# A two-layer attention and mixture-of-experts kernel: scores of tiles 2 to 7 with two heads per pass and the mask in the other 80 rows

## The chip, the cores and the metric

One core of one Trainium2 chip runs the whole program in one launch. The metric is device microseconds of that core, from start to end of the execution; less is better. Times of one profiled execution (its span, and rows of its trace) are in microseconds from the start of the span unless marked ns.

## What is computed

x is 8 sequences (called tiles here) of 128 tokens by 128 features; ctx is 8 by 77 keys by 128. Four steps add to x one after the other, all in float32 inputs and outputs. The reference, cut to what matters:

```python
# step a: attention with 16 heads of 8, masked keys at -1e15
q, k, v = split_heads(layernorm(x) @ Wq + bq), split_heads(ctx @ Wk + bk), split_heads(ctx @ Wv + bv)
scores = einsum('bhqd,bhkd->bhqk', q, k) / sqrt(8)
scores = where(mask, -1e15, scores)
x = x + merge(softmax(scores) @ v) @ Wo + bo
# step b: 8 experts, top 2 of a softmax router, on layernorm(x)
for e in range(8):
    a, b = split(h @ W1[e].T + b1[e])
    out = out + (a * sigmoid(b) @ Wo.T + bo) * comb[..., e:e + 1]
# step c: attention with 16 heads of 64 over the same ctx, gated by tanh(gate)
# step d: 16 small experts (silu(h@g) * (h@u)) @ d, top 2, and a shared one
```

## The kernel before

Work goes tile by tile (t = 0 to 7), each a block of 128 tokens on 128 partitions. Five instruction queues run side by side: `pe` (TensorE), `dve` (VectorE), `act` (ScalarE), `pool` (GpSimd) and `sp` (SyncE, which issues nearly all transfers). Each queue is built from generators, one per step and tile, whose pieces `weave` sorts by the due times in the table `AT`; the table sets only the order on each queue, semaphores do the rest. In step a every tile goes through `scores_a` (TensorE scores of three head groups, `GROUPS` = heads 0 to 3, 4 to 9, 10 to 15; VectorE maximum and subtraction, ScalarE exponential), then `step_a`: ten transpositions of the probabilities, ten value passes into the heads' bank (line 1593), the transposition of the result, the output product, and a last transposition (line 1610) that hands the tile to the experts of step b. Between these, TensorE works off 58 `fill` pieces: products of weights and context that later steps need, 32 of them for the keys of step c (three passes of 320 columns), and 20 for its values (three passes of 512), whose results go to a scratch tensor in HBM through a double buffer `vws`.

Scores need no head-by-head work because the keys of all heads stand side by side as blocks with zeros elsewhere. Tiles 0 and 1 take the queries as they are (128 rows) against `kbd`, blocks that GpSimd fills (line 815). Tiles 2 to 7 (`TS` = 2) use single-pass float32r with the value split in a high and a low part: 32 rows (four heads of 8) three times over (high x high, low x high, high x low) make 96 rows. For it the parts of keys and queries go out to `k_dram` and `q_dram` (lines 669, 679) and come back in the new partitions as `k_stack` and `q_stack` (lines 673, 683); GpSimd multiplies `k_stack` by a head mask into `keys_apart` (line 809), twice a tile. A pass serves at most four heads, so `pieces` cuts the groups into one, two and two passes. The mask is added ahead of them by a bfloat16 pass of the identity against `maskneg` (line 1564), one per group.

The values come the other way: VectorE adds the bias into `v_rows` (line 1145), laid out key, tile, head, and `values` (line 661) moves pieces of nine floats into the blocks `vbd` with 12 transfers.

Other names that the steps below touch: GpSimd's `setup` clears `vbd` and takes the inverse roots for the first normalisation (tiles 0 and 1 at line 761, the others at 764); `first_normed` and the transpositions after it give the queries `q_hi` (ScalarE, line 923) and `q_lo` (VectorE, line 1168); `experts` and `gated` are the expert products and their gating in step b; `normed` is a normalisation's last operation (line 1231); line 1201 is the maximum over keys in steps a and c; line 1445 makes a tile's result.

Of the kernel before, what the change touches and what calls it, by code (L numbers as in the profile page):

```python
# [44 lines left out]
TS = 2  # L45
NS, NQ = (B - TS) * KP, (B - TS) * S


def pieces(h0, h1):

    cuts = sorted({h0, h1} | {h for h in range(h0, h1) if h % 4 == 0})
    return list(zip(cuts, cuts[1:]))
# [18 lines left out]
    ),  # L71
    "act.experts_in": (
        (30.48, 31.04, 39.41, 46.20, 48.28, 54.35, 58.49, 64.30,),
    ),
    "act.fill": (
        (10.99, 13.64, 16.04, 16.56, 20.62, 21.14, 24.47, 24.99, 28.19, 28.71, 31.60, 33.20, 35.11, 37.27, 38.50,
         39.97, 41.43, 42.77, 44.06, 45.39, 47.93, 49.87, 52.65, 53.81, 56.19, 57.75, 61.12, 63.59, 65.90, 68.25,
         72.19, 74.92, 80.92, 83.08, 87.09, 89.78,),
    ),
    "act.keys_high": (  # L80
        (7.11,),
    ),
    "act.out_weights": (
        (14.17,),
        (14.39,),
# [7 lines left out]
        (17.07,),  # L93
        (18.45,),
        (18.87,),
        (22.93,),
    ),
    "act.step_a": (
# [8 lines left out]
    ),  # L107
    "act.step_b": (
# [4 lines left out]
    ),  # L113
    "act.step_c": (
# [8 lines left out]
    ),  # L123
# [1695 lines left out]
```

## Time and profile before

| | us |
|---|---|
| median of 3 runs | 268.32 (266.48 to 269.45) |
| the profiled execution | 269.24 |
| its span | 267.4 |
| mean granted TensorE clock | 0.981 |
| TensorE busy (matmuls) | 250.6, 94% |
| VectorE busy | 210.8, 79% |
| ScalarE busy | 153.0, 57% |
| GpSimd busy | 149.1, 56% |
| bytes moved by DMA | 24.69 MB in 39,611 packets |

The span is that of the profiled execution and 1.8 us shorter than its time. "Busy" counts the instructions' own durations; matmuls are pipelined and their ends are modelled, so the start-to-start distance of neighbours is the better measure of what one costs.

### The profile page before, as it was taken

To read this page: it belongs to the slowest core of one execution; us is meant where nothing else is said; L and a number is where in the kernel's file an instruction comes from. 1 tells how busy PE (TensorE), PEld (TensorE's weight loads), DVE (VectorE), ACT (ScalarE), POOL (GpSimd) and SP (SyncE) were. 2 spreads that over 40 slices of the span, in tenths; PEclk is the share of its full clock that TensorE was granted. 3 is DMA by queue.
4 is the path that set the end of the run, shared out by engine and by line. 5 is a ranking of instruction groups with operands and counts; after the bars stand their busy time and mean duration, and the time that the engine had idled before them with its cause. 6 is when DMAs were issued, how large, how long until landed. Compare 5 with 4: busy or idle time off the path is not lost.

```text
span 267.4 us, 5132 instructions
## 1 busy us (share of the span) xinstructions
PE 250.6 (94%) x1576; PEld 211.0 (79%) x1576; DVE 210.8 (79%) x659; ACT 153.0 (57%) x394; POOL 149.1 (56%) x159
## 2 busy tenths in 40 slices
PE   8889896999999999999998899889999999999985
PEld 5656895999888888887786686568888998988884
DVE  4898334796586559799999889999999999867840
ACT  3468533496475537867666666463666647455441
POOL 3865086499650007799878687345346566333330
PEclk9999779799999999999999999999999999999999
DMA  7975778222586476900000000003353300000000
GB/s 190 376 174 37 164 277 199 85 68 92 157 214 151 107 177 197 330 1 4 0 0 4 0 1 0 2 1 98 114 175 110 98 0 2 12 11 22 10 10 22
DMA packets 39611, 24.69 MB, mean 92 GB/s; under 512 B 12496, under 2 KB 35872, under 8 KB 39456
## 3 DMA queue, kind: packets, MB, share of 16 engines
q1 hardware_dynamic: 38864, 24.09, 32.6%
q10 hardware_dynamic: 720, 0.27, 0.4%
q8 instruction: 13, 0.21, 0.3%
q14 instruction: 14, 0.11, 0.1%
HBM read 16.94 MB, written 7.05 MB: 90 GB/s over the span
## 4 chain that ended last, share of the span: by engine, by line
PE 66%; DVE 10%; SPq 9%; issue 7%; DMA 4%; ACT 2%; POOL 1%; DVEq 0%; ACTq 0%
PE bank L1459 10%; PE bank L1461 9%; PE bank L1460 9%; PE bank L1697 7%; PE bank L1760 6%; PE bank L1593 6%; SPq L661 5%; PE bank L1671 5%; PE bank L1686 3%; PE bank L1581 3%; PE bank L1713 3%; SPq L651 3%; DMA wide_s<-rsh_in 2%; DVE ub L1329 2%; PE bank L1566 1%
## 5 line engine op out<-in xcount | busy, mean ns | idle before, releaser
L1201 DVE TENSOR_REDUCE mx<-bank 128x6 f32<-128x462 f32 (+1 forms) x48 | 27.5, 577 | 4.0 <-PE bank L1566 3.7
L1459 PE MATMUL bank<-w_hi,lhs_hi 128*128 128x512 f32 x64 | 28.3, 442 | 2.1 <-DVE ub L1329 2.1
L1329 DVE SCALAR_TENSOR_TENSOR ub<-th,bank 128x256 f32<-128x256 f32 x64 | 25.5, 411 | 4.2 <-ACT th L1013 3.9
L1013 ACT ACTIVATE th<-bank 128x256 f32<-128x256 f32 x64 | 23.6, 380 | 7.7 <-PE bank L1461 7.4
L858 POOL TENSOR_TENSOR p<-p,rinv 128x1232 f32<-128x1232 f32 x8 | 18.3, 2282 | 17.2 <-DVE rinv L1371 17.2
L753 POOL TENSOR_TENSOR scale<-var,root 128x1 f32<-128x1 f32 x24 | 13.3, 557 | 25.3 <-DVE var L1220 25.2
L1460 PE MATMUL bank<-w_lo,lhs_hi 128*128 128x512 f32 x64 | 25.3, 396 | 0.0
L1461 PE MATMUL bank<-w_hi,lhs_lo 128*128 128x512 f32 x64 | 25.3, 395 | 0.0
L869 POOL TENSOR_TENSOR inter<-z,comb 128x512 f32<-128x512 f32 x16 | 16.7, 1046 | 11.7 <-DVE comb L1437 9.2
L1593 PEld LDWEIGHTS bank<-vbd,pt 128*128 128x128 f32 x160 | 20.9, 205 | 1.2 <-issue 0.9
L1593 PE MATMUL bank<-vbd,pt 128*128 128x27 f32 (+1 forms) x160 | 20.5, 275 | 0.8 <-DMA vbd<-v_rows 0.8
L1697 PEld LDWEIGHTS bank<-vw,pt 128*128 128x128 f32 x160 | 19.5, 192 | 1.6 <-issue 1.2
L1023 ACT ACTIVATE us<-ub,comb 128x256 f32<-128x256 f32 x32 | 16.1, 508 | 7.8 <-DVE ub L1329 7.5
L1697 PE MATMUL bank<-vw,pt 128*128 128x128 f32 x160 | 20.3, 275 | 0.0
L1058 ACT ACTIVATE pt<-bank 128x512 f32<-128x512 f32 (+1 forms) x24 | 11.9, 526 | 13.8 <-PE bank L1686 13.7
L1671 PE MATMUL bank<-b_all,xn_t 128*128 128x462 f32 (+1 forms) x48 | 19.0, 513 | 0.5 <-DVE p L1358 0.5
L809 POOL TENSOR_TENSOR keys_apart<-k_stack,hmask_s 96x616 fp32r<-96x616 f32 x12 | 14.4, 1223 | 6.9 <-PE bank L1566 5.7
L1760 PE MATMUL bank<-down_s,pt 128*128 128x128 f32 x144 | 17.5, 276 | 0.7 <-ACT pt L1088 0.7
L1760 PEld LDWEIGHTS bank<-down_s,pt 128*128 128x128 f32 x144 | 16.9, 192 | 1.3 <-ACT pt L1088 1.0
L981 ACT ACTIVATE p<-p 128x462 f32<-128x462 f32 (+1 forms) x24 | 13.2, 550 | 7.7 <-DVE p L1243 7.5
L839 POOL TENSOR_TENSOR part<-ub,comb 128x1024 f32<-128x1024 f32 x8 | 15.2, 1896 | 4.3 <-issue 4.3
L1459 PE MATMUL bank<-wide_hi,lhs_hi 128*128 128x512 f32 (+1 forms) x40 | 16.8, 420 | 0.0
(191 smaller groups left out, 746.6 us busy)
## 6 DMA issues: line engine op xcount, KB each, us to landing
vw<-vw_scratch SPq DMA_DIRECT2D x8, 640.0 KB, 4.2
vw_scratch<-vws SPq DMA_DIRECT2D x8, 320.0 KB, 3.1
w_s<-w1t_in SPq DMA_DIRECT2D x8, 256.0 KB, 3.3
w_last<-w1last_in SPq DMA_DIRECT2D x8, 256.0 KB, 4.2
q_stack<-q_scratch SPq DMA_DIRECT2D x3, 384.0 KB, 6.6
vw_scratch<-vws SPq DMA_DIRECT2D x4, 256.0 KB, 3.8
wide_s<-gu_in SPq DMA_DIRECT2D x1, 1024.0 KB, 4.9
vw_scratch<-vws SPq DMA_DIRECT2D x4, 192.0 KB, 3.2
```

The costliest lines, as they stand in the source:

```text
L858: ps.tensor_tensor(keys_of(t), keys_of(t), rinv[:, t % 2, :].unsqueeze(2).broadcast_to([128, H, K]), ALU.mult).then_inc(c_norm, 1)
L869: ps.tensor_tensor(inter[:, t % 2, half * 512:(half + 1) * 512].rearrange("p (e f) -> p e f", f=F1), z2[:, half, :].rearrange("p (e f) -> ...
L1013: ac.activation(th[:, e % 4, :], bank[e % 4][:, F0:2 * F0], ACT.Tanh, scale=0.5).then_inc(b_tanh, 1)
L1201: ve.tensor_reduce(mx[:, t % 2, h0:h1], src[:, 0:(h1 - h0) * K].rearrange("p (h k) -> p h k", k=K), AX.X, ALU.max).then_inc(done, 1)
L1329: ve.scalar_tensor_tensor(out=ub[:, e, :], in0=th[:, e % 4, :], scalar=1.0, in1=bank[e % 4][:, 0:F0], op0=ALU.add, op1=ALU.mult).then_inc( ...
L1459: te.matmul(dst, a_hi_, b_hi_, start=True, stop=False)
L1460: te.matmul(dst, a_hi_, b_lo_, start=False, stop=False)
L1461: return te.matmul(dst, a_lo_, b_hi_, start=False, stop=True)
L1593: last = te.matmul(bank[HEADS_BANK][:, (half * HH + h0) * OW:(half * HH + h1) * OW], pt[:, t % 2, half * PC // 2 + c, :], vbd[:, t, half, ...
L1671: te.matmul(bank[g][:, 0:(h1 - h0) * K], tokens(xn_t, t), b_all[:, t, h0 * K:h1 * K], start=True, stop=True).then_inc(c_scores, 1)
L1697: last = te.matmul(bank[Y_C][:, 0:D], pt[:, t % 2, j, :], vw[:, t % 2, j, :], start=(j == 0), stop=(j == PC - 1))
L1760: last = te.matmul(bank[Y_D][:, 0:D], it[:, t % 2, j, :], down_s[:, j, :], start=(j == 0), stop=(j == IC - 1))
```

## The change

Scores of tiles 2 to 7 take two heads in a pass of 128 rows: 48 for the split parts (16 rows three times) and 80 for the mask. In the mask's rows the stationary operand is the transposed mask of the tile times -1e15 (`mask_f`, one row per key), and the moving one is an identity of 77 columns, once per head, written once by one transfer from `eye_r`. The bfloat16 passes are gone; a tile has eight passes of 154 columns in three groups. The key blocks are filled by transfers straight from `k_dram` (two a tile, every second row), into zeros that GpSimd writes once (`apart`); `q_stack` is loaded per tile as well (queries and mask rows), so both are double-buffered over tiles and `stacks(t)` runs six times. Parts of the queries go to scratch in two cuts of three tiles. Heads are reordered on the host so that rows of a pair are regular. `v_rows` and `vbd` are laid out with tile innermost, so each of the 12 transfers moves 576 contiguous bytes a row; VectorE's two value adds become four. VectorE prepares `eye_r` and `mask_f`. All tables of due times are new.

```diff
@@ sync queue @@
-                        sp.dma_start(vbd[row:row + n, :, :, c, at:at + OW].rearrange("p t a o -> p (t a) o"),
-                                     src[:, :, h, :]).then_inc(v_diag, 16)
+                        sp.dma_start(vbd[row:row + n, c, h - WINDOW[c][0], :, :],
+                                     v_rows[key:key + n, h, :, :]).then_inc(v_diag, 16)
...
+            def scratch():
+                yield
+                sp.wait_ge(mask_done, 1)
+                sp.dma_start(keys_apart[KR:KR + MR, :, :].bitcast(f32).rearrange("p s (h k) -> p (s h) k", k=K),
+                             eye_r[:, :].bitcast(f32).unsqueeze(1).broadcast_to([MR, 2 * H, K])).then_inc(stacked[0], 16)
                 sp.wait_ge(k_high, 1)
+                sp.dma_start(k_dram[0], k_hi[:, :].bitcast(f32)).then_inc(k_put, 16)
+                sp.dma_start(k_dram[2], k_hi[:, :].bitcast(f32)).then_inc(k_put, 16)
                 sp.wait_ge(k_low, 1)
...
+                sp.dma_start(k_dram[1], k_lo[:, :].bitcast(f32)).then_inc(k_put, 16)
+                for i in (1, 2):
...
+                    sp.wait_ge(q_high, i)
+                    sp.dma_start(q_dram[0, :, cut], q_hi[:, cut].bitcast(f32)).then_inc(q_put[i - 1], 16)
+                    sp.dma_start(q_dram[1, :, cut], q_hi[:, cut].bitcast(f32)).then_inc(q_put[i - 1], 16)
+                    sp.wait_ge(q_low, i)
+                    sp.dma_start(q_dram[2, :, cut], q_lo[:, cut].bitcast(f32)).then_inc(q_put[i - 1], 16)
+
+            def stacks(t):
+                yield
+                n = t - TS
+                if t == TS:
+                    sp.wait_ge(k_put, 48)
+                    sp.wait_ge(mask_done, 2)
+                    sp.wait_ge(apart_init, 2)
+                sp.wait_ge(q_put[t >= XGROUPS[1][1]], 48)
+                if t >= TS + 2:
+                    sp.wait_ge(a_scores, (t - 1) * 3)
+                for h in range(2):
+                    sp.dma_start(keys_apart[h:KR:2, t % 2, :].bitcast(f32).rearrange("p (g h k) -> p g h k", h=2, k=K)[:, :, h, :],
+                                 k_dram[:, :, n * KP:n * KP + K].rearrange("n (r h g) c -> h (n r) g c", h=2, g=HH)[h]
+                                 ).then_inc(stacked[t % 2], 16)
+                sp.dma_start(q_stack[0:KR, t % 2, :, :].bitcast(f32),
+                             q_dram[:, :, n * S:(n + 1) * S].rearrange("n (q g) c -> (n q) g c", g=HH)
+                             ).then_inc(stacked[t % 2], 16)
+                sp.dma_start(q_stack[KR:KR + MR, t % 2, :, :].bitcast(f32),
+                             mask_f[:, n * S:(n + 1) * S].bitcast(f32).unsqueeze(1).broadcast_to([MR, HH, S])
+                             ).then_inc(stacked[t % 2], 16)
@@ GpSimd @@
+            def apart():
+                for i in range(2):
+                    yield
+                    if i == 0:
+                        pool.wait_ge(scale8_done, 1)
+                    ps.tensor_scalar(keys_apart[0:KR, i, :], root[0:KR, 0:1].broadcast_to([KR, HK]), 0.0, None,
+                                     ALU.mult).then_inc(apart_init, 1)
...
-                    for g in (0, 2):
-                        ps.tensor_tensor(
-                            stacked_keys(t)[:, g * 4 * K:(g + 2) * 4 * K].rearrange("p (g h k) -> p g h k", g=2, k=K),
@@ VectorE @@
+                    for a in range(2):
+                        ve.tensor_tensor(v_rows[:, :, 8 * i + a:8 * i + 8:2, 0:HD].rearrange("p h t d -> p t h d"),
+                                         bank[4 + i][0:KP, :].rearrange("p (t a h d) -> p t a h d", a=2, h=HH, d=HD)[:, :, a],
...
+                ve.tensor_copy(eye_r[:, :], id_s[0:MR, 0, 0:K]).then_inc(mask_done, 1)
+                yield
+                loaded(dve, "maskt")
+                ve.tensor_scalar(mask_f[:, :], mask_u[:, :], MASKED, None, ALU.mult).then_inc(mask_done, 1)
@@ TensorE, scores of tiles 2 to 7 @@
-                        pe.wait_ge(a_kbd, blocks(t) + min(g + 1, 2))
-                        te.matmul(by_key, idb[:, :], masked, start=True, stop=False)
-                        for a, b in pieces(h0, h1):
-                            last = te.matmul(dst[:, (a - h0) * K:(b - h0) * K], q_stack[:, a // 4, (t - TS) * S:(t - TS + 1) * S],
-                                             stacked_keys(t)[:, a * K:b * K], start=False, stop=(b == h1))
+                        if g == 0:
+                            pe.wait_ge(stacked[t % 2], 64 * ((t - TS) // 2 + 1) + 16 * (t % 2 == TS % 2))
+                        for h in range(h0, h1, 2):
+                            last = te.matmul(dst[:, (h - h0) * K:(h - h0 + 2) * K], q_stack[:, t % 2, h // 2, :],
+                                             keys_apart[:, t % 2, h * K:(h + 2) * K], start=True, stop=True)
@@ due times, TensorE step_a: the value pass's second half, and the transposition that hands a tile to the experts; by tile @@
-        (29.76, 35.13, 53.61, 60.92, 75.60, 78.94, 87.11, 97.72,),
+        (31.17, 37.02, 44.45, 51.65, 59.96, 68.69, 82.82, 94.06,),
-        (39.49, 69.62, 82.08, 89.58, 104.99, 113.47, 121.27, 129.10,),
+        (51.54, 62.68, 75.97, 86.69, 99.81, 123.86, 132.38, 145.33,),
@@ due times, VectorE step_d: a tile's result @@
-        (216.69, 221.13, 227.49, 230.61, 236.84, 244.29, 248.20, 251.64,),
+        (223.41, 228.02, 230.82, 235.82, 243.81, 249.45, 251.96, 255.40,),
```

## Rows read from the trace of the kernel before

**Rows 1.** The page, part 1: busy us, share of the span, instructions
```profile
PE 250.6 (94%) x1576; PEld 211.0 (79%) x1576; DVE 210.8 (79%) x659; ACT 153.0 (57%) x394; POOL 149.1 (56%) x159
```
**Rows 2.** Windows: length; busy us by engine; granted clock, DMA share, GB/s
```profile
20.00:50.00 30.00, 26.07 (x169) 22.50 (x169) 15.55 (x34) 14.72 (x33) 14.25 (x14) 0.83 0.71 170
110.00:150.00 40.00, 36.74 (x198) 29.16 (x196) 38.53 (x154) 26.25 (x88) 35.12 (x43) 1.00 0.10 28
```
**Rows 3.** Timeline of TensorE, two waits: start, us, instruction, [idle before, releaser]
```profile
28.92 1.80 PE L1593 MATMUL bank<-vbd,pt 128*128 128x27 f32 x10 [0.78 <-DMA vbd<-v_rows]
...
46.28 0.29 PE L1564 MATMUL bank<-maskneg,idb 128*128 128x308 bf16 x1 [2.21 <-issue]
```
**Rows 4.** Timeline of the sync queue, 10 to 50 us
```profile
10.60 15.77 SPq L661 DMA_DIRECT2D vbd<-v_rows  x12
...
31.85 0.43 SPq L679 DMA_DIRECT2D q_scratch<-q_lo  x1
...
37.02 1.28 SPq L683 DMA_DIRECT2D q_stack<-q_scratch  x3
```
**Rows 5.** DMA issues: count, KB each, median us from issue to landing
```profile
q_stack<-q_scratch SPq DMA_DIRECT2D x3, 384.0 KB, 6.6
...
k_scratch<-k_hi SPq DMA_DIRECT2D x1, 240.0 KB, 3.0
```
**Rows 6.** Windows of 1 us about the two falls of the clock
```profile
28.00:29.00 1.00, 0.22 (x4) 0.11 (x1) 0.06 (x1) 0.91 (x2) 0.00 (x0) 1.00 0.97 338
45.00:46.00 1.00, 0.00 (x0) 0.00 (x0) 0.00 (x0) 0.00 (x0) 0.00 (x0) 1.00 0.88 227
48.00:49.00 1.00, 1.00 (x5) 1.00 (x5) 1.00 (x3) 0.00 (x0) 0.00 (x0) 0.50 0.40 150
```
**Rows 7.** Timeline of TensorE: starts of score groups, and of what follows each
```profile
51.35 0.30 PE L1564 MATMUL bank<-maskneg,idb 128*128 128x308 bf16 x1
...
51.63 0.32 PE L1459 MATMUL bank<-ctx_hi,a_hi 128*128 128x320 f32 x1
...
54.66 0.37 PE L1564 MATMUL bank<-maskneg,idb 128*128 128x462 bf16 x1
...
55.12 0.31 PE L1459 MATMUL bank<-ctx_hi,a_hi 128*128 128x320 f32 x1
...
59.19 1.19 PE L1593 MATMUL bank<-vbd,pt 128*128 128x27 f32 x10
60.22 0.39 PE L1459 MATMUL bank<-ctx_hi,a_hi 128*128 128x320 f32 x1
```
**Rows 8.** Window of the value products' stores
```profile
70.00:100.00 30.00, 29.80 (x195) 25.79 (x195) 19.42 (x48) 16.63 (x38) 6.45 (x7) 1.00 0.67 168
```
**Rows 9.** Timeline of VectorE: low half of the queries of tiles 2 to 4
```profile
20.66 0.61 DVE L1168 SCALAR_TENSOR_TENSOR q_lo<-bank,cols_s,q_hi 128x384 fp32r<-128x384 f32 x1
```
**Rows 10.** GpSimd: three groups of lines (busy us, mean ns), then its timeline
```profile
L809 POOL TENSOR_TENSOR keys_apart<-k_stack,hmask_s 96x616 fp32r<-96x616 f32 x12 | 14.4, 1223 | 6.9 <-PE bank L1566 5.7 <-DMA k_stack<-k_scratch 1.2
L858 POOL TENSOR_TENSOR p<-p,rinv 128x1232 f32<-128x1232 f32 x8 | 18.3, 2282 | 17.2 <-DVE rinv L1371 17.2
L758 POOL MEMSET vbd<- 128x1620 f32 x1 | 1.4, 1448 | 0.1
...
7.39 5.11 POOL L815 TENSOR_TENSOR kbd<-k_t,hmask_s 128x308 f32<-128x308 f32 x6 [0.95 <-ACT k_t L907]
```
**Rows 11.** Timeline: tile 7's value pass on TensorE, the last result on VectorE
```profile
105.10 2.31 PE L1593 MATMUL bank<-vbd,pt 128*128 128x27 f32 x20
...
265.14 0.29 DVE L1445 TENSOR_TENSOR yb<-bank,xr 128x128 f32<-128x128 f32 x1 [3.27 <-PE bank L1760]
```
**Rows 12.** VectorE: a normalisation (min/median/max ns), and the third stage's first maximum
```profile
L1231 DVE TENSOR_SCALAR xh_a<-xr,ag,scale x8: 335/802/2016, 42.6 to 137.2; 128x127 f32<-128x127 f32 x8
...
163.29 1.95 DVE L1201 TENSOR_REDUCE mx<-bank 128x4 f32<-128x308 f32 x3
```

More of the change, by code:

```diff
@@ L45 @@
 TS = 2
+KR, MR = 48, 80
 NS, NQ = (B - TS) * KP, (B - TS) * S
-def pieces(h0, h1):
-    cuts = sorted({h0, h1} | {h for h in range(h0, h1) if h % 4 == 0})
-    return list(zip(cuts, cuts[1:]))
 F_WQ, F_A, F_M, F_B, F_VW = 0, 2, 6, 10, 42
@@ L360 @@
     "sp.more_loads": (
-        (7.74,),
+        (6.45,),
     ),
     "sp.result": (
-        (217.00, 221.44, 227.82, 230.94, 237.17, 244.62, 248.53, 251.97,),
+        (223.73, 228.34, 231.15, 236.15, 244.14, 249.78, 252.29, 255.73,),
+    ),
+    "sp.scratch": (
+        (20.67,),
+        (24.78,),
+        (29.17,),
     ),
     "sp.stacks": (
-        (23.71,),
-        (27.64,),
-        (28.93,),
-        (34.53,),
+        (27.44, 30.46, 36.33, 41.37, 48.78, 55.13,),
     ),
     "sp.values": (
-        (9.31,),
+        (9.40,),
     ),
     "sp.values_out": (
-        (61.75,),
-        (64.22,),
-        (66.55,),
-        (69.24,),
-        (72.81,),
-        (75.54,),
-        (81.55,),
-        (83.71,),
-        (87.72,),
-        (90.41,),
+        (71.99,),
+        (74.09,),
+        (76.61,),
+        (79.21,),
+        (81.22,),
+        (83.83,),
+        (86.12,),
+        (88.44,),
+        (91.11,),
+        (93.34,),
     ),
@@ L420, in build @@
 def build(nc, x, ctx_t, mask, w0, bv, cols, rows, w1t, w1last, wgt_in, wglast, wo0, wq, wk, wv, wout, gate, gu, rsh,
-          down, ident, hmask, out):
+          down, ident, hmask, mask_t, out):
     f32, f32r, bf16, u8 = mybir.dt.float32, mybir.dt.float32r, mybir.dt.bfloat16, mybir.dt.uint8
@@ L530, in build @@
         w1_last = sb("w1_last", [128, 2, 512])
-        sets = (("ctx", "w0a"), ("eye", "w0b"), ("cols", "hmask"), ("x0",), ("x1",), ("mask", "bv"), ("less", "wq"), ("wk",),
-                ("wout", "gate", "wv"), ("wg", "wgl"), ("rows",), ("wo0",), ("gu", "rsh"), ("down",))
+        sets = (("ctx", "w0a"), ("eye", "w0b"), ("cols", "hmask"), ("x0",), ("x1",), ("mask", "bv"), ("maskt",), ("less", "wq"), ("wk",),
+                ("wout", "gate", "wv"), ("wg", "wgl", "rows"), ("wo0",), ("gu", "rsh"), ("down",))
         set_done = [sem("load_" + "_".join(names)) for names in sets]
@@ L667, in stacks @@
                 sp.wait_ge(k_low, 1)
-                for n, half in enumerate((k_hi, k_lo)):
-                    sp.dma_start(k_dram[n], half[:, :].bitcast(f32)).then_inc(k_put, 16)
-                yield
-                sp.wait_ge(k_put, 32)
-                for n, half in enumerate((0, 1, 0)):
-                    sp.dma_start(k_stack[32 * n:32 * n + 32, :, :],
-                                 k_dram[half].rearrange("(g r) c -> r g c", g=4)).then_inc(k_stacked, 16)
-                yield
@@ L729, in result @@
                 sp.dma_start(out[t], yb[:, t % 2, :]).then_inc(d_out[t % 2], 16)
-            weave(*once("sp.loads", loads()), *once("sp.values", values()), *once("sp.stacks", stacks()), *once("sp.more_loads", more_loads()),
+            weave(*once("sp.loads", loads()), *once("sp.values", values()), *once("sp.scratch", scratch()), *each("sp.stacks", stacks, range(TS, B)), *once("sp.more_loads", more_loads()),
                   *once("sp.experts_in", experts_in()), *once("sp.values_out", values_out()),
@@ L757, in setup @@
                 link(ps.memset(root[:, :], -0.5))
[L758 removed]
+                ps.memset(vbd[:, VBD_DVE:, :, :, :], 0.0).then_inc(vbd_init, 1)
                 yield
@@ L883, in step_d @@
                 weigh(t, 1)
-            weave(*once("pool.setup", setup()), *once("pool.keys_low", keys_low()), *each("pool.experts_in", experts_in), *each("pool.step_a", step_a),
+            weave(*once("pool.setup", setup()), *once("pool.keys_low", keys_low()), *once("pool.apart", apart()), *each("pool.experts_in", experts_in), *each("pool.step_a", step_a),
                   *each("pool.step_b", step_b), *each("pool.step_c", step_c), *each("pool.step_d", step_d))
@@ L1780 @@
     eye = np.eye(128, dtype=np.float32)
+    order = np.arange(D).reshape(HH, 2, HD).transpose(2, 1, 0).reshape(D)
     less_last = eye.copy()
@@ L1786 @@
         "ctx_t": np.pad(ctx_1024, ((0, 0), (0, KP - K), (0, 0))).reshape(NKP, D).T,
-        "mask": mask_Bx1xSxS2_bk1[:, 0].transpose(1, 0, 2),
-        "w0": np.stack([L0_xattn_Wk, L0_xattn_Wv, L0_xattn_Wq, L0_xattn_Wo], axis=1),
-        "cols": np.stack([L0_xattn_bq, L0_xattn_bk, L1_xattn_ln_gamma, L1_xattn_ln_beta], axis=1),
+        "mask": mask_Bx1xSxS2_bk1[0:TS, 0].transpose(1, 0, 2),
+        "mask_t": np.pad(mask_Bx1xSxS2_bk1[TS:, 0].transpose(2, 0, 1), ((0, MR - K), (0, 0), (0, 0))),
+        "w0": np.stack([L0_xattn_Wk[:, order], L0_xattn_Wv, L0_xattn_Wq[:, order], L0_xattn_Wo], axis=1),
+        "cols": np.stack([L0_xattn_bq[order], L0_xattn_bk[order], L1_xattn_ln_gamma, L1_xattn_ln_beta], axis=1),
         "bv": L0_xattn_bv.reshape(1, D),
```

199 lines of the change are left out of this document (92 added, 107 removed), and 308 rows, old and new, of the table AT.

## The prediction

> **What bounds the kernel now.** I read the page's busy shares first: TensorE 94%, VectorE 79% [rows 1]. An average does not say which stage a change touches, so busy time by stretches came next. Between 20 and 50 us TensorE is busy 26.07 of 30 at a mean granted clock of 0.83; from 110 to 150 VectorE is busy 38.53 of 40 beside a TensorE at 36.74 [rows 2]. So time can be won before 50 us, and on TensorE's own instruction count where it isn't waiting for VectorE, and it is lost where the order of the work feeds one of the two late.
>
> **TensorE's first 50 us.** Two waits stand there in the timeline: 0.78 us for the block transfers of the values, and 2.21 us before the first scores of tile 2 [rows 3]. The second belongs to q_stack: its copies go to scratch by 31.85, its three loads are issued at 37.02 [rows 4], and such a load lands 6.6 us after its issue [rows 5]. The clock falls after the second 28:29, in which TensorE is busy 0.22 us, and again after 45:46, in which it does nothing; at 48:49 it is 0.50, the 1.2 GHz level [rows 6]. A mean of 0.83 over 30 us is 10.2 us at half speed, worth 5.1 us if all of it had run at 2.4 GHz [rows 2].
>
> **Scores of tiles 2 to 7.** Removed per tile: three mask passes and five key passes. At the full clock the group of four heads takes 0.28 us (51.35 to 51.63), a group of six 0.46 (54.66 to 55.12) [rows 7]; with two of these that is 1.20 us a tile. Added: eight passes of 154 columns, each with weights of its own. A group of six has 154 mask and 154 key columns more than the small one, for 0.18 us; 308 columns at 2.4 GHz are 0.13, so a 154 pass pays no more per column than a wide one, give or take its weights. Short passes are held by their weights: ten with 27 columns take 59.19 to 60.22, 0.103 us each [rows 7]. 8 x 0.103 = 0.82 us saves 0.38 a tile, **2.3 us** for six. Bounds: nothing, if 128 rows, weights and handing over cost as much as before, and 3.1 us, the mask's 1,232 columns a tile at 2.4 GHz.
> "TensorE: Matmul & The Clock Gate" of the Trainium skill (section "Wait — 56ns, not 53.3ns?") gives the start-to-start of warm passes as the columns by the clock plus 2.5 ns. By that, 67 ns a pass (an estimate), the saving would be 4.0 us instead of 2.3. The ten value passes disagree: 27 columns would be 14 ns, and they take 103.
>
> **Transfers.** The values went as 12 transfers of 36-byte pieces (16 for each of 640 rows) and kept the sync queue for 15.77 us from 10.60; an ordinary issue is 0.43 [rows 4]. Now a row is one piece of 576 bytes and the 12 cost some 5 us, so the wait of 0.78 us goes. Each of tiles 2 to 7 now needs four transfers: 384 pieces of 308 bytes, 384 and 640 of 512 bytes, 1,408 in all. The stores of the value products are 10,240 rows of 512 bytes, alone on the queue from 70 to 100 at a DMA share of 0.67 [rows 8]: 20.1 us of all 16 engines, 31 ns of one engine a piece. Four transfers are then 2.75 us, behind 4 x 0.43 = 1.7 us of issue. When is the first set there? The low half of tiles 2 to 4's queries is made at 20.66 + 0.61 [rows 9]; it comes about 4 us later (next part), its store lands 3.0 us on as k_hi's does [rows 5], near 29, and the stack is complete at 33 to 35 instead of 46.28. TensorE's new order has one product fill ahead of those scores instead of eleven, so little covers them. I take back 0.8 + 2.2 = **3.0 us** of old waits and set **1.0** (0 to 3) for the new one. A later set overwrites a buffer two tiles old; the due times lay 6.1 to 7.4 us between its freeing and its use, against 1.7 us of issue and 3.0 to 6.6 of landing.
> As for the clock, the second slow stretch has lost its cause, but the beginning is thinner than before: I take **2.0 us** of the 5.1, bounds 0 and 5.1.
>
> **GpSimd and VectorE.** Gone are 12 multiplies of 1.22 us [rows 10]; their cover is the fills, which TensorE works meanwhile, so directly they are worth nothing. Added are two clears of 1,232 columns. Nothing like them stands in the trace: a memset of 1,620 is 1.45 us, an operation on two operands of 1,232 is 2.28 [rows 10]. By width and by being arithmetic they are nearest the second; I take 2.3 each. They stand ahead of the key blocks of tile 0, which start at 7.39 and last 5.11 [rows 10], behind them the scale of tiles 2 to 7 and, for it, their normalised rows, queries and all stacks: 3 to 4 us later. The new order puts two weight fills among the first scores, so part is covered: **+1.7 us**, bounds 0 and 4.6. VectorE's value adds become four of half the size and its masks add about a microsecond; both lie ahead of the same late chain and are in the 1.7.
>
> **Value stores.** In due times the value fills lie 28.7 us apart from first to last before, 22.0 after. The stores alone need the 20.1 us, so a loose double buffer becomes tight: **+0.5 us**, bounds 0 and 3.
>
> **The order behind the front.** Every table is new. Tile 7's value pass begins at 105.10 and lasts 2.31, so its second half, due 97.72, starts near 106.25; the last result, due 251.64, runs at 265.14 [rows 11]. The code lays 153.9 us between them, the chip took 158.9. The new tables have 94.06 and 255.40, 161.3 us, with three experts fewer done in front, laid 0.7 us apart, 2.1 us: the same work stands 5.3 us further apart. Due times set only an order, so that is the upper bound, and zero, the same work on the same engines, the lower. The mechanism is visible in the order. Tile 7's transposition for the experts stood a whole tile ahead of need (due 129.10, its first expert 144.48), now 145.33 against 148.70, with four entries between, 1.5 us of TensorE, to cover a copy, a split on two engines and their handovers; tile 5's is due 123.86 for 113.47. VectorE has no slack to make it good: its 128x127 normalisation takes 0.335 us at best and up to 2.016, 0.802 in the median [rows 12], beside a busy GpSimd. I take **+4.4**.
>
> **Sum** against the span of 267.4: -2.3 - 3.0 + 1.0 - 2.0 + 1.7 + 0.5 + 4.4 = +0.3. The profiled execution took 269.24 us, 1.8 outside the span, and 0.9 over the median; the difference is put on the median of 268.32: **268.6 us**.
>
> **Rivals.**
> *The gain stays (0.22), faster.* If the late tiles fit into the pauses that remain, the order costs 1 instead of 4.4: 265.2, and with more of the clock back down to 263. For it: the queues work the same instructions, and the early waits are plain [rows 3]. Against it: VectorE's 38.53 of 40 [rows 2].
> *The stack is late for every tile (0.18), slower.* With the old loads' 6.6 us [rows 5] a set needs 1.7 + 6.6 = 8.3 us against 6.1 to 6.4 of cover for tiles 4, 6 and 7 and 7.4 for tile 5: 7.2 us late in all. Half hides behind fills; 3.6 more give 272.2. It decides once landing takes over 4.5 us. For it: the w1 loads share the queue. Against: only 2.75 us of engine time.
> "DMA: Bandwidth & Descriptors" of the Trainium skill (Specifications) asks for 512 bytes or more a piece for line rate and has smaller ones read, modified and written. By that rule the 384 short pieces would count double, 3.5 us instead of 2.75 (an estimate), which pushes toward this case; no row here times 308-byte pieces.
> *The passes save nothing (0.12).* Weights and handing over eat the 2.3 us: 270.9.
> *More half clock (0.08).* A thinner start puts slow stretches into full work and none of the 2.0 comes back, 1 is lost: 271.6.
> The forecast's own case has 0.40 and the range 266.5 to 270.5.
>
> **Chances.** About 1% is what a measurement of this kernel can tell from no change, so the marks are 265.6 and 271.0. Faster is nearly all of the gain case and a tail of the forecast: 0.24. Slower is most of the late stack and of the clock case, half of the third and a tail: 0.29. Within 1%: 0.47. What leaves two in ten out is 264.0 to 273.0.
>
> **What would show it.** Score groups of tiles 2 to 7 at 0.21, 0.31 and 0.31 us on TensorE. First scores of tile 2 at 33 to 36, behind a wait under 3 us that a transfer ends; waits ahead of later scores under 0.5 us. Key blocks of tile 0 ending past 12. The first maximum of the third stage, at 163.29 now [rows 12], at 163 to 165: before 161 the term of 4.4 was wrong. If transfers release TensorE tile after tile, the second rival holds; if the slow stretches grow beyond 10.2 us, the fourth.

## The result, and the profile after

| | before | after |
|---|---|---|
| median of the runs, us | 267.47 (266.48 to 269.45) | 290.32 (285.54 to 294.71) |
| ratio, with its 95% interval | | 1.074 [1.057, 1.092] |
| span of the profiled execution, us | 267.4 | 283.7 |
| mean granted TensorE clock, profiled execution | 0.981 | 0.970 |
| the same, the other runs | | 0.924, 0.941, 0.947 |

The change makes the kernel 7.4% slower: 19.8 us by this ratio, 22.9 by the medians, and 16.3 us by the spans, since the profiled execution is the fastest of the four. Some executions of a kernel are some per cent slower at a lower granted clock, two of the four after the change among them; ratios here and below leave these out and can differ from those of the medians. The page's busy line stands beside [rows 1]:

```profile
PE 251.5 (89%) x1576; PEld 210.6 (74%) x1576; DVE 213.0 (75%) x663; ACT 153.6 (54%) x394; POOL 141.3 (50%) x149
```

TensorE works 0.9 us more in a span 16.3 us longer, so the time went into waits. The windows say where; columns as in [rows 2]:

```profile
10.00:20.00 10.00, 2.43 (x10) 1.85 (x11) 9.93 (x19) 0.86 (x2) 8.26 (x7) 0.63 0.50 179
20.00:50.00 30.00, 25.18 (x167) 19.74 (x167) 19.48 (x44) 16.73 (x35) 11.65 (x10) 0.84 0.67 169
40.00:50.00 10.00, 6.69 (x35) 6.36 (x35) 4.07 (x10) 4.25 (x10) 2.49 (x2) 0.67 0.79 210
110.00:150.00 40.00, 36.79 (x196) 29.28 (x195) 34.34 (x133) 26.32 (x82) 28.77 (x35) 1.00 0.44 123
```

From 10 to 20 us TensorE works 2.43 us and VectorE 9.93. From 20 to 50 it has about as much as before (25.18 us for 26.07); from 110 to 150 VectorE has 34.34 us of work where it had 38.53 [rows 2], a stage that starts late. VectorE's mask conversion before:

```profile
7.00 0.47 DVE L1138 TENSOR_SCALAR maskneg<-mask_s 128x616 bf16<-128x616 uint8 x1
```

The first 20 us on VectorE and GpSimd after:

```profile
6.54 3.53 DVE L1135 TENSOR_SCALAR xh<-xr,ag,scale 128x128 f32<-128x128 f32 x2 [0.82 <-POOL scale L779]
9.99 5.87 DVE L1152 TENSOR_SCALAR maskneg<-mask_s 128x154 bf16<-128x154 uint8 x1
...
17.73 0.62 DVE L1166 TENSOR_SCALAR tt<-id_s,cols_s 128x128 f32<-128x128 f32 x1
```
```profile
6.59 6.65 POOL L801 TENSOR_SCALAR keys_apart<-root 48x1232 fp32r<-48x1232 f32 x2
13.22 5.03 POOL L830 TENSOR_TENSOR kbd<-k_t,hmask_s 128x308 f32<-128x308 f32 x6
20.52 1.60 POOL L782 TENSOR_TENSOR scale<-var,root 128x6 f32<-128x6 f32 x1 [2.27 <-DVE var L1130]
```

A clear takes 3.3 us, not the 2.3 assumed. More than that, VectorE is held: its normalisation of two tiles, 0.60 us before, takes 3.53 and ends at 10.07, just behind the end of the first clear, and `maskneg`, a quarter of the size that it had before, lasts 5.87 us, until 15.86, while GpSimd works from 6.59 to 18.25 without a pause. Of VectorE's 9.93 us of busy time from 10 to 20, 5.86 are this one hold. What it makes late, and the waits for the stacks (TensorE, as in [rows 3]):

```profile
18.68 2.05 PE L1535 MATMUL bank<-tt,wq_s 128*128 128x128 f32 x8 [6.88 <-DVE tt L1167]
...
20.52 1.23 PE L1579 MATMUL bank<-kbd,q_t 128*128 128x308 f32 x2
...
45.03 1.32 PE L1587 MATMUL bank<-keys_apart,q_stack 128*128 128x154 f32 x5 [2.96 <-DMA q_stack<-mask_f]
...
67.17 0.46 PE L1587 MATMUL bank<-keys_apart,q_stack 128*128 128x154 f32 x3
67.46 0.35 PE L1483 MATMUL bank<-ctx_hi,a_hi 128*128 128x320 f32 x1
...
72.42 0.42 PE L1587 MATMUL bank<-keys_apart,q_stack 128*128 128x154 f32 x2 [0.97 <-DMA q_stack<-mask_f]
72.68 0.39 PE L1602 MATMUL bank<-id_s,p 128*128 128x128 f32 x2
```

The sync queue, with the 12 value transfers, the identity rows and what follows them:

```profile
17.83 7.61 SPq L660 DMA_DIRECT2D vbd<-v_rows  x12
...
26.59 0.70 SPq L666 DMA_DIRECT2D keys_apart<-eye_r  x1
27.33 4.85 SPq L669 DMA_DIRECT2D k_scratch<-k_hi  x1
```

The score groups themselves came out as forecast: 72.42 to 72.68 is 0.26 us for four heads, 67.17 to 67.46 is 0.29 for six, 0.84 a tile instead of 1.20. The next lines answer to [rows 11, 12]: the second half of tile 7's value pass, the third stage's first maximum and the last result:

```profile
115.61 1.20 PE L1614 MATMUL bank<-vbd,pt 128*128 128x27 f32 x10
179.98 0.48 DVE L1225 TENSOR_REDUCE mx<-bank 128x4 f32<-128x308 f32 x1
281.45 0.29 DVE L1469 TENSOR_TENSOR yb<-bank,xr 128x128 f32<-128x128 f32 x1 [3.27 <-PE bank L1781]
```

Tile 7's second half comes 9.4 us late (106.25 before) and the last result 16.3. The work behind the pass takes 165.8 us for 158.9. All of that difference lies ahead of the third stage: from its first maximum to the last result it is 101.5 us, and was 101.9.

### The profile page after: what moved, and what is told of

The parts are those of the page before. It is cut to its first block, busy times and chain, and to the rows that moved or that the text cites. A ratio compares the mean times of both kernels' runs of the same rounds, so it can differ in the third digit from the quotient of the medians.

```text
span 283.7 us, 5143 instructions
## 1 busy us (share of the span) xinstructions
PE 251.5 (89%) x1576; PEld 210.6 (74%) x1576; DVE 213.0 (75%) x663; ACT 153.6 (54%) x394; POOL 141.3 (50%) x149
## 4 chain that ended last, share of the span: by engine, by line
PE 56%; DMA 12%; DVE 10%; SPq 9%; issue 6%; ACT 3%; POOL 3%; DVEq 0%; ACTq 0%
PE bank L1483 9%; PE bank L1485 8%; PE bank L1484 8%; PE bank L1718 6%; PE bank L1781 6%; PE bank L1692 4%; DMA w_last<-w1last_in 3%; PE bank L1707 3%; PE bank L1734 3%; DMA vw_scratch<-vws 3%; SPq L660 3%; PE bank L1614 2%; DVE maskneg L1152 2%; DMA wq_s<-wq_in 2%; DMA wide_s<-rsh_in 2%
## 5 line engine op out<-in xcount | busy, mean ns | idle before, releaser
L1225 DVE TENSOR_REDUCE mx<-bank 128x6 f32<-128x462 f32 (+1 forms) x48 | 27.3, 578 | 13.3 <-PE bank L1587 10.1
L771 POOL TENSOR_TENSOR scale<-var,root 128x1 f32<-128x1 f32 x24 | 13.3, 558 | 39.9 <-DVE var L1244 39.9
L1353 DVE SCALAR_TENSOR_TENSOR ub<-th,bank 128x256 f32<-128x256 f32 x64 | 26.1, 414 | 9.2 <-ACT th L1029 8.2
L813 POOL TENSOR_TENSOR w_s<-w_s,w_last 127x512 f32<-127x512 f32 x8 | 10.2, 1273 | 20.7 <-DMA w_last<-w1last_in 20.6
L1614 PEld LDWEIGHTS bank<-vbd,pt 128*128 128x128 f32 x160 | 19.7, 195 | 0.5 <-issue 0.3
L1614 PE MATMUL bank<-vbd,pt 128*128 128x27 f32 (+1 forms) x160 | 19.5, 267 | 0.0
L1072 ACT ACTIVATE pt<-bank 128x512 f32<-128x512 f32 (+1 forms) x24 | 11.8, 525 | 13.5 <-PE bank L1707 13.3
L1483 PEld LDWEIGHTS bank<-w_hi,lhs_hi 128*128 128x128 f32 x64 | 12.1, 189 | 6.6 <-DVE ub L1353 4.3
```

The costliest lines, as they stand in the source:

```text
L1225: ve.tensor_reduce(mx[:, t % 2, h0:h1], src[:, 0:(h1 - h0) * K].rearrange("p (h k) -> p h k", k=K), AX.X, ALU.max).then_inc(done, 1)
L1353: ve.scalar_tensor_tensor(out=ub[:, e, :], in0=th[:, e % 4, :], scalar=1.0, in1=bank[e % 4][:, 0:F0], op0=ALU.add, op1=ALU.mult).then_inc( ...
L1483: te.matmul(dst, a_hi_, b_hi_, start=True, stop=False)
L1614: last = te.matmul(bank[HEADS_BANK][:, (half * HH + h0) * OW:(half * HH + h1) * OW], pt[:, t % 2, half * PC // 2 + c, :], vbd[:, c, 0:h1 - ...
```

## Experiments

Each time is a median; "before" is the kernel before in the same session, 269.0 to 269.7 us. Line numbers shift by a few between kernels. The first four tell the changed kernel's parts apart.

**The clears alone.** First in the changed kernel (e1), then the reverse in the kernel before (e2), into a tensor that is written again later:

```diff
-                    ps.tensor_scalar(keys_apart[0:KR, i, :], root[0:KR, 0:1].broadcast_to([KR, HK]), 0.0, None,
-                                     ALU.mult).then_inc(apart_init, 1)
+                    ps.memset(keys_apart[0:KR, i, :].bitcast(f32), 0.0).then_inc(apart_init, 1)
@@ e2, on the kernel before @@
+                pool.wait_ge(scale8_done, 1)
+                for i in range(2):
+                    ps.tensor_scalar(b_all[0:48, i, :].bitcast(f32r), root[0:48, 0:1].broadcast_to([48, HK]), 0.0, None, ALU.mult)
```

> The changed kernel with one edit: GpSimd's two clears of the key blocks (48x1232) are plain memsets instead of a tensor_scalar on a broadcast column. Theory A (the clears, 6.65 us together, and the key blocks right behind them keep VectorE's normalisation at 6.54 and its maskneg at 9.99 from going on until 15.86): a memset is about 1.1 us, the two VectorE instructions take under 1 us, the first scores start near 12 to 14 instead of 20.5, and the time falls by 7 to 10 us against the changed kernel, to 279 to 283 us. Rival B (most of the loss is the new order of the work and the stacks; what is late at 20 us is made good later): the first scores come early as well, but the time stays above 286 us.

> The kernel before with one addition: the same two tensor_scalar clears of 48x1232 on GpSimd, on a part of b_all that is written later, at the same place (behind the first inverse root, ahead of the key blocks). Theory A: VectorE's normalisation and maskneg are held as in the changed kernel, the first scores move from 11.4 to about 20 and the whole kernel is 7 to 10 us slower than before, 275 to 278. Rival B: the fills give cover and the whole is at most 3 us slower, under 271.

e1 took 281.8 us, ratio 1.042 [1.035, 1.049], 8.5 us below the change. e2 took 278.2, 1.030 [1.024, 1.036], 9.2 us above before. Both are within Theory A's 7 to 10. VectorE and GpSimd in e2:

```profile
6.20 3.53 DVE L1124 TENSOR_SCALAR xh<-xr,ag,scale 128x128 f32<-128x128 f32 x2 [0.82 <-POOL scale L761]
9.65 6.77 DVE L1141 TENSOR_SCALAR maskneg<-mask_s 128x616 bf16<-128x616 uint8 x1
```
```profile
6.25 6.65 POOL L764 TENSOR_SCALAR b_all<-root 48x1232 fp32r<-48x1232 f32 x2
12.88 5.62 POOL L818 TENSOR_TENSOR kbd<-k_t,hmask_s 128x308 f32<-128x308 f32 x6
```

Nobody waits for these clears by a semaphore and VectorE isn't given more work; its conversion of the mask still takes 6.77 us where it took 0.47. Two GpSimd instructions that nobody waits for cost 9 us. That the clears cost this is shown. They also start GpSimd's own key blocks late, at 12.88 us instead of 7.39, and no run separates that from the hold. The trace of the changed kernel points to VectorE: the wait of 6.88 us ahead of the first scores is ended by its `tt`, and the key blocks are done at 18.25, before these scores start. Behind e1, some 13 us stay.

**The old order (e3)** and **the value blocks alone (e5)**. e3 is the changed kernel with the due times of before, its new pieces put in where they fit, with the clears at 21.5 and 23.0; e5 is the kernel before with `v_rows`, `vbd`, the 12 transfers and the four adds of the change.

```diff
@@ e3: all tables as before, and @@
+    "pool.apart": ((21.50,), (23.00,)),
+    "sp.scratch": ((12.50,), (20.50,), (24.50,)),
+    "sp.stacks": ((25.00, 28.90, 42.30, 46.90, 51.00, 64.00,),),
@@ e5, on the kernel before @@
-        vbd = sb("vbd", [128, B, 2, PC // 2, 3 * OW])
+        vbd = sb("vbd", [128, PC // 2, 3, 2 * B, OW])
```

> The changed kernel's operations in the order of the kernel before: its tables of due times, with places added for the new steps only (the two clears late, at 21.5 and 23; the stacks of tiles 4 to 7 right behind the scores of the tile two before). Theory C (the new order costs on its own): with the clears out of VectorE's way and the old order, the time is 262 to 267 us, at or below the kernel before, as the passes save 2 us and the q_stack wait of 2.2 goes. Theory A alone (all of the loss is the clears): the same as e1 within 2 us. If the passes and transfers themselves cost, it is over 270.

> The kernel before with only the values' part of the change: v_rows and vbd with tile innermost, 12 transfers of 576-byte pieces, four adds on VectorE. The sync queue's 15.8 us for them fall to 5 to 8, the wait of 0.78 us ahead of tile 0's value pass goes, key and query copies go out some 9 us earlier. If q_stack's wait of 2.21 us depends on the queue, the gain is 2 to 4 us (264 to 266); if it depends on the queries' halves, 1 us or nothing.

e3: 277.0, 1.026 [1.020, 1.032], 13.3 us below the change and still 8 above before: 262 to 267 was wrong. The 13.3 are those of the order and of the later clears together. e5: 268.7, 0.999 [0.995, 1.004], where 264 to 266 was forecast if the queries waited for the queue. In its trace the wait of 0.78 us is gone and the scores of tile 2 start at 43.56 instead of 46.28, but behind a wait of 4.06 instead of 2.21. The value blocks by themselves change nothing that can be measured, and the layout is not where the loss is.

**What is left under the old order.** e6 writes e3's clears as memsets; e8 also issues tile 7's stack ahead of the first value store; e9 also moves the transfer of the identity rows behind the keys' stores.

```diff
@@ e8: due times @@
-        (25.00, 28.90, 42.30, 46.90, 51.00, 64.00,),
+        (25.00, 28.90, 42.30, 46.90, 51.00, 61.00,),
```

> Edit: the changed kernel with the due times of before and with its two clears written as memsets, still behind the first inverse roots of tiles 2 to 7 as in the run with the old order. Theory A (the multiplying clears hold VectorE and keep GpSimd 6.6 us): the part of them that was left in the old-order run goes, VectorE's first normalisations of tiles 2 to 7 take under 1 us again instead of 2.7, the first scores of tile 2 come at 43 to 45, and the time is 270 to 273. Theory C (what is left over the kernel before in the old-order run sits in SP's queue, the stacks ahead of the value stores): less than 2.5 us of the 9 goes, 274.5 to 277; the waits for the scratch buffer of values at 73 to 84 stay at 4 us together.

> Edit: the kernel with the old order and memsets, with the stack of tile 7 issued ahead of the first value store, instead of between the first and the second. Theory C: the waits of 0.4, 1.9 and 1.8 us before value fills at 73 to 84 go to under 1 in all, and the time is 2 to 4 us below the same kernel without this edit. Theory D (that wait is only moved, since TensorE's work of these microseconds is taken in a different order and the experts' tiles wait for the tiles' chains, not for the fills): within 1 us of it.

> Edit: as before it, and the transfer of the identity rows (2,560 pieces) goes behind the three transfers of the keys to scratch, not ahead of them. Theory E (the issue of many small pieces blocks SP's queue and makes the stack of tile 2 late): the first keys go out to scratch in under 1 us of issue instead of 3.5 us, the first scores of tile 2 come 1 to 3 us sooner, the time falls by 0.5 to 2. Rival: the stack of tile 2 needs the identity rows as well, so it waits for the same bytes, and the time stays within 0.7.

279.1, 279.2 and 279.0 us (ratios 1.036 [0.996, 1.075], 1.044 [1.029, 1.060], 1.041 [1.017, 1.064]): no step helped, and both forecasts for e6 were too low. With memsets the old order gains little or nothing over the new one (e1: 281.8, 1.042), though e9's stores of the keys are issued in 0.59, 0.43 and 0.46 us. In the traces tile 0's value pass is at 29 us and tile 2's first scores at 40.5, 5.8 us sooner than before. Then TensorE stands idle. e9's sync queue, GpSimd, ScalarE and TensorE:

```profile
34.84 1.68 SPq L687 DMA_DIRECT2D keys_apart<-k_scratch  x2
...
37.87 0.63 SPq L705 DMA_DIRECT2D w_s<-w1t_in  x1
...
71.61 1.66 SPq L687 DMA_DIRECT2D keys_apart<-k_scratch  x2
...
74.68 11.02 SPq L716 DMA_DIRECT2D vw_scratch<-vws  x10
```
```profile
42.98 1.26 POOL L805 TENSOR_TENSOR w_s<-w_s,w_last 127x512 f32<-127x512 f32 x1 [5.13 <-DMA w_last<-w1last_in]
```
```profile
44.28 0.63 ACT L981 ACTIVATE w_hi<-w_s 128x512 fp32r<-128x512 f32 x1 [4.47 <-POOL w_s L805]
44.81 0.41 ACT L964 ACTIVATE b_all<-bank 128x308 f32<-128x308 f32 x1
```
```profile
45.28 0.41 PE L1475 MATMUL bank<-ctx_hi,a_hi 128*128 128x320 f32 x1 [3.53 <-ACT b_all L964]
...
80.67 0.79 PE L1475 MATMUL bank<-m_hi,ctx_hi 128*128 128x512 f32 x1 [6.51 <-DVE vws L1208]
```

Read it upwards. TensorE waits 3.53 us for ScalarE's copy; ScalarE waits 4.47 with an expert's weight split that stands ahead of the copy; GpSimd waits for that weight's transfer; and the transfer was issued at 37.87, behind eight transfers of two stacks (34.17 before). At 80.67 it is the same with the value stores: the first is issued at 74.68, behind tile 7's stack, which itself waited for tile 5's scores until 71.61; before, it went at 70.19.

**Two pieces of the sync queue moved (e10), and stacks on another queue (e11).**

```diff
@@ e10, on e9 @@
 "sp.experts_in"
-        (32.50,),
+        (28.00,),
 "sp.stacks"
-        (25.00, 28.90, 42.30, 46.90, 51.00, 61.00,),
+        (25.00, 28.90, 42.30, 46.90, 51.00, 65.00,),
@@ e11: w1 as in e10, and the stacks of tiles 4 to 7 issued in ScalarE's queue @@
+    "act.stacks": ((44.95, 49.40, 53.05, 65.45,),),
```

> Edit: the kernel with the old order, memsets and the identity transfer last, in which two pieces of SP's queue change places: the third w1 load (expert 2) goes ahead of the stack of tile 3, not behind it, and the stack of tile 7 goes behind the second value store, not ahead of the first. Theory F (what is left over the kernel before are transfers held up in SP's queue by the stacks: the w1 parts, 5.1 us late on GpSimd and 4.5 on ScalarE, which keep TensorE idle 3.5 us at 41.8, and the value stores, which keep it idle 6.5 us at 74.2): both idle stretches shrink to under 1.5 us each and the time is 4 to 8 us below the kernel without this edit, 271 to 275. Rival G (TensorE's idle time there is work that it would have to wait for in any case, since VectorE and the tiles' chains set the end): within 1.5 us of it, 277.5 to 280.

> Edit: as before it, but the stacks of tiles 4 to 7 are issued from ScalarE's queue, behind the exponentials of the tile two before, so that none of them stands in SP's queue. Theory F: no w1 load or value store waits behind a stack any more; 1 to 3 us below the kernel with the pieces exchanged, 269 to 272, about the kernel before. Rival H (each stack keeps ScalarE's queue for 2.9 us of issue, ahead of the copies b_all and vws that TensorE's fills wait for): ScalarE's copies come 2 to 3 us late four times, and the time is 1 to 6 us above it.

e10: 272.0 us, 1.009 [1.004, 1.014], 7 us less for two places in a queue, as theory F had it. e11: 280.3, 1.029 [1.022, 1.036], 8.3 above e10 where rival H allowed 6. The waits in its trace point to H all the same: 1.56, 2.16 and 2.07 us of TensorE for ScalarE's copies. TensorE in e10:

```profile
40.51 0.43 PE L1579 MATMUL bank<-keys_apart,q_stack 128*128 128x154 f32 x2
...
42.76 0.41 PE L1475 MATMUL bank<-ctx_hi,a_hi 128*128 128x320 f32 x1 [0.98 <-ACT b_all L964]
...
52.16 0.42 PE L1579 MATMUL bank<-keys_apart,q_stack 128*128 128x154 f32 x2 [2.42 <-DMA q_stack<-mask_f]
...
74.42 0.50 PE L1475 MATMUL bank<-m_hi,ctx_hi 128*128 128x512 f32 x1 [1.89 <-DVE vws L1208]
```

3.53 became 0.98 and 6.51 became 1.89, the second a little over the 1.5 expected. With memsets, the old order and these two places, the whole change is 0.9% slower than the kernel before, not faster. A wait of 2.42 us for a stack now stands before tile 4, in place of the old 2.21 [rows 3]. The next run says what its fewer passes are worth.

**What the removed passes are worth (e7).**

```diff
@@ on the kernel before @@
-                        te.matmul(by_key, idb[:, :], masked, start=True, stop=False)
...
-                                             stacked_keys(t)[:, a * K:b * K], start=False, stop=(b == h1))
+                                             stacked_keys(t)[:, a * K:b * K], start=True, stop=True)
```

> Edit: the kernel before with the mask's passes of tiles 2 to 7 left out (18 bfloat16 passes, 1,232 columns a tile), so masked keys are not masked there; nothing else is changed. It bounds what the change can save on TensorE: 1.20 us of scores a tile become 0.6 to 0.7, 3 us in all. Theory P (TensorE sets the end and the saved passes come through in full, as the prediction took it for 2.3 us): 265 to 267. Rival Q (the scores are bound by the maximum, subtraction and exponential behind them, or the clock takes it back): within 1 us of before.

269.0 us against 269.7, ratio 1.005 [0.999, 1.011]. The passes are shorter, 0.23 and 0.33 us for the groups that took 0.28 and 0.46 [rows 7]:

```profile
50.57 0.39 PE L1565 MATMUL bank<-keys_apart,q_stack 96*128 96x308 f32 x1
50.80 0.31 PE L1459 MATMUL bank<-ctx_hi,a_hi 128*128 128x320 f32 x1
...
53.73 0.49 PE L1565 MATMUL bank<-keys_apart,q_stack 96*128 96x154 f32 x2
54.06 0.31 PE L1459 MATMUL bank<-ctx_hi,a_hi 128*128 128x320 f32 x1
```

That is 0.31 us a tile off TensorE, 1.9 for six tiles, nearly the change's 0.36 a tile; the run leaves the masking out of these tiles. The time does not show it: rival Q's size came, and whether the scores' successors or the clock take it back is open. In the trace tile 7's value pass begins at 103.46 instead of 105.10, but the last result is at 264.43 instead of 265.14, so the lead shrinks behind the front to 0.7 us, within what two executions of a kernel differ by.

**The clears and the new due times, each put back into the mended kernel.** e12 is e10 with the multiplying clears behind the first inverse roots; e10 has its memsets at 21.5 and 23.0, so e12 changes kind and place. e13 is the changed kernel with memsets and the third w1 load ahead of tile 3's stack. e14 and e15 split the new tables: e14 is e10 with the new order only for pieces due behind 99 us, e15 with the new order only for those due ahead of 96.

```diff
@@ e12, on e10: "pool.apart", and @@
-        (21.50,),
-        (23.00,),
+        (4.39,),
+        (4.40,),
...
-                    ps.memset(keys_apart[0:KR, i, :].bitcast(f32), 0.0).then_inc(apart_init, 1)
+                    ps.tensor_scalar(keys_apart[0:KR, i, :], root[0:KR, 0:1].broadcast_to([KR, HK]), 0.0, None,
+                                     ALU.mult).then_inc(apart_init, 1)
@@ e13, on e1: "sp.experts_in" @@
-        (34.19,),
+        (29.30,),
@@ e14, every due time x of e10's tables (n: the same piece in e13's tables); e15 with the two exchanged and 96.0 @@
-        x
+        x if x < 99.0 else 1000 + n
```

> Edit: the kernel with the two pieces of SP's queue exchanged (272.0 us), with the change's own clears put back: two multiplications on GpSimd right behind the first inverse roots. Theory A: VectorE's first two normalisations and the mask's conversion beside them take 3.5 and 6 us again, not 0.6 and 0.2, the first scores come at 20 instead of 11.2, and the time is 8 to 10 us above, 280 to 282. Rival: the 4 us of other work that those clears delay on TensorE at the start is recovered later, as the stack of tile 2 sets the next step anyway: 275 to 278.

> Edit: the changed kernel with its own due times, with the clears as memsets (281.8 us) and the third w1 load (expert 2) issued ahead of the stack of tile 3. Theory F (the w1 load behind the stacks costs as much under these due times as under the old ones): 275 to 278. Theory B (the new due times cost 4 us by themselves, and the w1 wait is only 1.4 us of TensorE's time there): 279 to 282, still 7 us or more above the same kernel with the old due times.

> Edit: the kernel with the two pieces of SP's queue exchanged (272.0 us, the old due times), where every piece that is due behind 99 us takes the order of the change's own due times on all five queues; the front keeps the old one. Theory B1 (behind the front the new order costs 5.9 us: from tile 7's value pass to the last result the traces of all kernels with old due times take 160 to 161 us, of both with new ones 165.8): 276.5 to 279. Rival B2 (that stretch is longer only because the front hands over its tiles otherwise): within 1.5 us of 272.

> Edit: the other half: pieces that the new tables have due before 96 us take the new order, all behind them the old one. Theory B1: what is left of the 13 us between 285.0 and 272.0, some 7, all of it ahead of tile 7's value pass, from the scores of tile 2 that wait for their stack with one product fill in front and from the half clock behind that wait: 277.5 to 281, and 160 to 161 us from the value pass to the end. Theory B2: nearly all of the 13, 283 to 286.

| | us | ratio to before | above e10 |
|---|---|---|---|
| e12, clears back | 279.8 | 1.034 [1.027, 1.041] | 7.8 |
| e13, new due times | 285.0 | 1.056 [1.050, 1.063] | 12.9 |
| e14, new order behind 99 us | 277.9 | 1.039 [1.026, 1.051] | 5.9 |
| e15, new order ahead of 96 us | 281.4 | 1.048 [1.040, 1.056] | 9.3 |

On this mended kernel the new due times cost 12.9 us, more than the clears. That is not their price everywhere: with the sync queue as it was, the old order came out 2.7 us lower (e1, e6), and moving the w1 load under the new order came out 3 us higher (e13 against e1, 1.056 and 1.042, in two sessions). So theory F holds for the old order only, e13's own forecasts were both too low, and the order and the two places win their 9.8 us (e1 to e10) only together.

Half of e15's detail missed. From the second half of tile 7's value pass (112.14) to the last result it takes 165.3 us. The 160 to 161 forecast were counted from the first half; from the second it is 158.7 in e10. So the pass comes 5.3 us later than in e10, and 6.5 us more are lost behind it, though the order there is the old one; the two traces lie 11.8 us apart, the medians 9.3. In e14, with the new order there, it takes 163.7, and with both (e13) 165.8. The two halves therefore overlap and don't add up. In all of them the loss stands ahead of the third stage's first maximum, at 163.75 in e10; here e14 and e15:

```profile
169.88 0.48 DVE L1217 TENSOR_REDUCE mx<-bank 128x4 f32<-128x308 f32 x1
```
```profile
175.58 1.95 DVE L1217 TENSOR_REDUCE mx<-bank 128x4 f32<-128x308 f32 x3
```

From there to the last result all take 101.5 to 101.9 us. What the new front does, in e13's TensorE:

```profile
33.56 0.38 PE L1482 MATMUL bank<-ctx_hi,a_hi 128*128 128x320 f32 x1 [0.34 <-DVE m_lo L1200]
33.79 0.31 PE L1483 MATMUL bank<-ctx_lo,a_hi 128*128 128x320 f32 x1
33.93 0.31 PE L1484 MATMUL bank<-ctx_hi,a_lo 128*128 128x320 f32 x1
34.08 1.03 PE L1601 MATMUL bank<-id_s,p 128*128 128x128 f32 x8
39.17 1.22 PE L1586 MATMUL bank<-keys_apart,q_stack 128*128 128x154 f32 x5 [4.05 <-DMA q_stack<-mask_f]
```

One product fill, then a wait of 4.05 us. The stack is there at 39.2; in e10 the same scores run at 40.51 without a wait, behind 11 fills since 31.5. So the new order gains 1.3 us at these scores and leaves ten fills for later. That they then keep TensorE from the experts is argued, not shown by a run of its own. e15 has the same wait, 4.92 us before 39.92. Windows of e13, e15 and e10:

```profile
40.00:50.00 10.00, 8.72 (x50) 8.55 (x50) 6.01 (x17) 3.70 (x9) 1.31 (x2) 0.67 1.00 220
```
```profile
40.00:50.00 10.00, 9.33 (x42) 9.19 (x43) 4.59 (x12) 3.03 (x7) 1.26 (x1) 0.50 1.02 222
```
```profile
40.00:50.00 10.00, 8.77 (x63) 8.04 (x61) 8.42 (x20) 6.34 (x16) 6.12 (x5) 1.00 0.79 201
```

Behind the wait TensorE has its fills to do and is granted 0.67 and 0.50 of its clock, 1.2 GHz in all of e15's ten microseconds: 42 matmuls where e10 does 63. There the wait is followed by work at half the clock.

## Why the prediction was wrong

Forecast were 268.6 us and a range up to 273.0, with slower by over 1% at 0.29. By its steps:

- **GpSimd and VectorE, +1.7 (0 to 4.6): the step that failed first.** The clears were sized at 2.3 us each (3.3 measured) and counted only as a late start of what stands behind them on GpSimd. No cost was given to VectorE. It measured 7.8 us (e12), 8.5 (e1) and 9.2 (e2), beyond its upper bound, and the key blocks' mark, an end past 12, could not tell: they end at 12.50 before as well, and at 18.25 after. "GPSIMD Engine Reference" of the Trainium skill (1. Specifications) says that GpSimd's SBUF interfaces are shared with VectorE, with contention for VectorE instructions in a two-port mode or with two SBUF inputs. The trace agrees that they disturb each other, with 5.87 us for an operation of under 0.5; it does not show the mode.
- **The order, +4.4 (0 to 5.3).** Behind the front it measured 5.9 (e14), a little above its bound: in the traces 5.4 lie between tile 7's pass and the third stage, where the prediction put them. That the missing cover of the tiles' transpositions is the cause was not tested, and e15 loses 6.5 there with the old order. For the order of the front there was no term, and it cost 9.3 (e15). The prediction saw the sign of it, one fill ahead of the scores instead of eleven, and booked a wait of 1.0; it did not ask where the other fills go and at which clock they run.
- **Stack wait, +1.0 (0 to 3).** 2.96 us before tile 2, ended by a transfer, was within the bound by luck: the scores came at 45.03, not at 33 to 36, as everything ahead of them was late too. With 0.34 and 0.97 later it is 4.3 in all. That stacks and the w1 loads share a queue was a clause in a rival. Under the old order their places in it are worth 7 us (e9 to e10).
- **Clock, -2.0 (0 to 5.1).** Nothing came back. At half speed stood 10.2 us before and, as the missing 0.03 of the profiled 283.7 us, 17.0 after, so the fourth rival's own sign was met. The span times the missing share of the clock, an upper bound, is 5.1 us before and 8.5 in the profiled execution after; for the other three, at 0.924 to 0.947, it is 15 to 22. The fourth rival was right in kind (0.08) and too small at 1 us; how much of the clock is cause and how much follows from the waits, no run separates.
- **Scores, -2.3 (0 to 3.1).** 0.36 us a tile on TensorE where 0.38 was forecast, right. On the path to the end of the kernel before it is nothing measurable (e7): the third rival, "the passes save nothing", by another cause, since the passes do save. What they are worth in e10 was not measured.
- **Old waits, -3.0.** The 0.78 us for the value blocks are gone, but the blocks alone are worth nothing (e5). The 12 transfers kept the queue 7.61 us, not 5.
- **Value stores, +0.5.** The changed kernel shows two waits for them or their copies, 0.47 and 0.29 us.

From the terms the front was to win 4.1 us. It lost: tile 7's second half went from 106.25 to 115.61. The first maximum of the third stage came at 179.98 instead of 163 to 165, 7.3 us of that behind the pass, so the whole loss stands before the third stage.

The steps add up by their ratios to before: 1.074 for the change, 1.042 with memsets (e1), 1.009 with the old order and the two places as well (e10). So the clears are 3.2% of the loss, order and places together 3.3%, and the rest of the change 0.9%. The single costs measured on e10, 7.8, 5.9 and 9.3 us, give 25.8 with its own 2.8, more than the 22.9 of the medians and the 19.8 of the ratio, as the two halves of the order overlap.

## What to carry to other kernels

An instruction that nobody waits for is not free: look at what else moves data beside it, and try a plain memset where a multiplication by zero does the same. When a change adds transfers to a queue, follow every piece behind them to the engine that it feeds and to what stands behind it there; two places in a queue were worth 7 us here, under the old order, and nothing under the new one. Work that stood in front of a wait is its cover. Take it away and the wait is paid, here with work at half the clock behind it (e15). And before building for fewer passes, leave them out once and see whether the end moves.

## What the runs showed of the hardware

- **GpSimd holds VectorE.** `maskneg` lasts 0.47 us before GpSimd's stretch of work, 5.87 to 6.77 (changed kernel, e2, e12) beside two multiplications of 48x1232 and the block operations that follow without a pause, 1.93 beside memsets (e1, e13 and e15; 2.33 us for both memsets). Its own size hardly matters: 128x616 took 6.77 (e2), 128x154 took 6.53 (e12) and 0.23 beside an idle GpSimd (e10). "Trainium Architecture — The Big Picture" of the Trainium skill (What this means for kernel authors) calls the port pair that the two share an exclusive lock and no split of bandwidth; the trace agrees, with the same 6.5 us for a quarter of the data.
- **A busy share can be a hold.** VectorE shows 99% of the stretch from 10 to 20 us, of which `maskneg`, 0.23 us of work, has 5.86.
- **An issue can wait for pieces ahead of it.** Behind the transfer of the identity rows, 2,560 pieces, the next issue on the sync queue took 4.85 us, in e9 4.41, for 0.43 to 0.63 of others like it.
- **One kernel, several clocks.** Ten executions of e10 took from 269.4 us at a mean granted clock of 1.000 to 279.3 at 0.957. Ten of e5 stayed within 266.5 and 270.5, at 0.981 to 0.994. Why one spreads more than the other is open.
